# Setup, token weights and first self-attention of a two-layer decoder in one program without barriers

## The chip, the cores and the metric

The kernel runs on one NeuronCore of a Trainium2 chip. The metric is the device time of one execution in microseconds (us); less is better.

## The reference, cut to what matters

Two post-norm decoder layers work on x of 16 sequences x 128 tokens x 256 features. Each layer has a self-attention, a cross-attention and a feed-forward part, each followed by a residual sum and a layer norm. The change lies in the first self-attention, a mixture of local causal attention and attention over compressed tokens:

```python
q = rope(rmsnorm(x @ Wq + bq))                  # 16 heads of 128
w_cmp = softmax((x @ Wcmp + bcmp).reshape(C, 4)) # token weights, four tokens to an entry
entries = einsum("cr,crh->ch", w_cmp, x.reshape(C, 4, 256))
ck, cv = rope(rmsnorm(entries @ Wk + bk)), entries @ Wv + bv
lk, lv = rope(rmsnorm(x @ Wlk + blk)), x @ Wlv + blv
o = 0.5 * attend(q, top8(ck), cv) + 0.5 * causal(q, lk, lv)
x = layernorm(x + o @ Wo + bo)
```

## The kernel before

The kernel is a row of programs. Each opens a block with an instruction stream for every engine (SP, ACT, DVE, PE, POOL), and at its end frees its semaphores behind a barrier of all engines. Inside a program the engines meet by semaphores alone.

`setup` (from L152) is the first. SP and ACT both issue loads. SP: six small biases, half of x, the weights of the token logits, eight tables of cosines, sines and masks, then Wq and Wlk. ACT: the other half of x, the identity and the causal mask, then (behind a wait for DVE) three transfers that spread the biases over rows, then bq, blk, Wlv, Wk, Wv and Wo. DVE splits the biases into three bf16 parts and casts identity and mask. The big weights land behind the barrier, each with a semaphore of its own.

`l0_token_weights` (from L986) multiplies the whole of x by Wcmp (L1009), sums (L1010), and takes a softmax over four tokens, with two transposes on PE and one exponential on ACT. The result is `wcol`, one column for each sequence.

`l0_attention` (from L271) first loads two norm weights and the bias blv (L387, L388). DVE multiplies the tables by the norm weights (L762, L764), clears `cv` (L766) and makes a constant in `kT` (L768); PE waits for the last of these (`tables`) before its first product. Then sixteen passes follow, one for each sequence, as a software pipeline: every engine has a written order of pieces, each with a lag in passes, and the first passes are unrolled while the others run in a loop. In the first pass PE turns x (L460) and makes q0 to q3, k0 to k3, the entries, the compressed keys and v0 to v3 (L488); a piece q0 is a chunk of 512 columns in four products. DVE adds the biases (L790) as each chunk comes, then sums squares (L823) and applies the tables (L799, "cos_q"). `token_weights` (L831) scales the membership table by a column of `wcol`; it stands near the head of DVE's order, and the entries on PE wait for it. `output_bias` on PE uses the constant in `kT` and Wo at the start of the second pass.

Two banks of PSUM take the chunks in turn, so that PE may be at most two chunks ahead of DVE's additions.

Of the kernel before, what the change touches and what calls it, by code (L numbers as in the profile page):

```python
# [150 lines left out]
def setup(core, ahead):  # L151


    nc, A = core.nc, core.A
    rows = BIAS_LEN // P
    with ExitStack() as ctx:
        def sb(name, shape, dt=F32):
            return ctx.enter_context(nc.sbuf_tensor(name, shape, dt))

        causal_f = sb("causal_f", [P, P])  # L160
        whole = sb("bias_whole", [rows, P])
        rest = sb("bias_rest", [rows, 2, P])
        parts = sb("bias_parts", [rows, 3, P], BF16)
        sem = semaphores(nc, ctx)
        loaded, bias_in, made, spread = (sem("setup_" + n) for n in ("loaded", "bias_in", "made", "spread"))
        block = ctx.enter_context(nc.Block())

        half = B // 2

        @block.sync  # L170
        def _(sp):
            for name, n in BIASES:
                at = BIAS_AT[name] // P
                sp.dma_start(whole[at:at + n // P, :], A[name].rearrange("(a p) -> a p", p=P)).then_inc(bias_in, 16)
            sp.dma_start(core.x[:, 0:half, :], A["x"][0:half, :, :].rearrange("b p h -> p b h")).then_inc(loaded, 16)
            ahead.load_first(sp)
            ahead.load_query_key(sp)
            sp.wait_ge(loaded, 64)

        @block.scalar  # L180
        def _(act):
            act.dma_start(core.x[:, half:B, :], A["x"][half:B, :, :].rearrange("b p h -> p b h")).then_inc(loaded, 16)
            act.dma_start(core.ident[:, :], A["c_ident"]).then_inc(loaded, 16)
            act.dma_start(causal_f[:, :], A["c_causal"]).then_inc(loaded, 16)
            act.wait_ge(made, 6)
            for j in range(3):
                act.dma_start(core.bias_rows[j:j + 1, :].rearrange("o (a p) -> o a p", p=P),
                              parts[:, j, :]).then_inc(spread, 16)
            ahead.load_value_output(act)
            act.wait_ge(spread, 48)  # L190

        @block.vector
        def _(dve):
            dve.wait_ge(bias_in, 16 * len(BIASES))
            dve.tensor_copy(parts[:, 0, :], whole[:, :]).then_inc(made, 1)
            dve.wait_ge(made, 1)
            dve.tensor_tensor(rest[:, 0, :], whole[:, :], parts[:, 0, :], ALU.subtract).then_inc(made, 1)
            dve.wait_ge(made, 2)
            dve.tensor_copy(parts[:, 1, :], rest[:, 0, :]).then_inc(made, 1)
            dve.wait_ge(made, 3)  # L200
            dve.tensor_tensor(rest[:, 1, :], rest[:, 0, :], parts[:, 1, :], ALU.subtract).then_inc(made, 1)
            dve.wait_ge(made, 4)
            dve.tensor_copy(parts[:, 2, :], rest[:, 1, :]).then_inc(made, 1)
            dve.memset(core.bias_rows[:, :], 0.0).then_inc(made, 1)
            dve.memset(core.ones[:, :], 0.0).then_inc(made, 1)
            dve.wait_ge(made, 7)
            dve.memset(core.ones[0:3, :], 1.0)
            dve.wait_ge(loaded, 64)
            dve.tensor_copy(core.identb[:, :], core.ident[:, :])
            for j in range(4):  # L210
                dve.tensor_copy(core.causal[:, j, :], causal_f[:, :])
            dve.memset(core.neghalf[:, :], -0.5)

# [9 lines left out]
class AttentionWeights:  # L223


    def __init__(self, core, ctx):
# [3 lines left out]
        def sb(name, shape):  # L230
# [13 lines left out]
        self.tables = [(t[:, :], A[name]) for t, name in zip(self.cos + self.sin + [self.cmask, self.member],  # L244
                                                             ("c_cos", "c_cos", "c_cos_c", "c_sin", "c_sin", "c_sin_c",
                                                              "c_cmask", "c_member"))]

    def load_first(self, eng):

        eng.dma_start(self.cmp[:, :], self.A["L0_attn_Wcmp"].rearrange("h o -> (h o)").partition_broadcast(P)).then_inc(self.cmp_in, 16)  # L250
        eng.dma_start(self.cmp_bias[:, :], self.A["L0_attn_bcmp"].partition_broadcast(P)).then_inc(self.cmp_in, 16)
        for dst, src in self.tables:
            eng.dma_start(dst, src).then_inc(self.tables_in, 16)

    def load_query_key(self, eng):

        for dst, src, sem in zip(self.qkv, ("L0_attn_Wq", "L0_attn_Wlk"), self.qkv_in):
            eng.dma_start(dst[:, :, :], self.A[src].rearrange("(t p) n -> p t n", p=P)).then_inc(sem, 16)

    def load_value_output(self, eng):  # L260

        A = self.A
        for dst, src, sem in zip(self.bias, ("L0_attn_bq", "L0_attn_blk"), self.bias_in):
            eng.dma_start(dst[:, :], A[src].partition_broadcast(P)).then_inc(sem, 16)
        eng.dma_start(self.qkv[2][:, :, :], A["L0_attn_Wlv"].rearrange("(t p) n -> p t n", p=P)).then_inc(self.qkv_in[2], 16)
        for j, name in enumerate(("L0_attn_Wk", "L0_attn_Wv")):
            eng.dma_start(self.c[:, :, j * D:(j + 1) * D], A[name].rearrange("(t p) n -> p t n", p=P)).then_inc(self.comp_in, 16)
        eng.dma_start(self.o[:, :, :], A["L0_attn_Wo"].rearrange("(h p) n -> p h n", p=P)).then_inc(self.o_in, 16)


def l0_attention(core, wcol, weights):  # L271
# [3 lines left out]
    with ExitStack() as ctx:  # L275
# [11 lines left out]
        def count(name, per):  # L287
# [45 lines left out]

        proj = [ps(f"a0_p_proj{i}", [P, BANK]) for i in range(2)]
# [4 lines left out]
        p_o = ps("a0_p_o", [P, BANK])  # L339

        loaded, tables, blv_turned, bias_made, bias_up = (sem(n) for n in ("loaded", "tables", "blv_turned", "bias_made",
                                                                           "bias_up"))
        LOADS, TABLES = 3, 11
# [40 lines left out]
        @block.sync  # L384
        def _(sp):
            for j, name in enumerate(("L0_attn_qn_w", "L0_attn_kn_w")):
                sp.dma_start(wn[:, j, :], A[name].partition_broadcast(P)).then_inc(loaded, 16)  # L387
            sp.dma_start(y[0:NH, 0:D], A["L0_attn_blv"].rearrange("(h d) -> h d", d=D)).then_inc(loaded, 16)  # L388
            sp.wait_ge(loaded, 16 * LOADS)
            for j in range(3):  # L390
                sp.wait_ge(weights.qkv_in[j], 16)
            sp.wait_ge(weights.o_in, 16)

        @block.gpsimd
        def _(pool):
            for c in (tile_in, res_up, root_h, root_c, root_l):
                c.open(pool)

# [39 lines left out]
        def _(pe):  # L438
            for c in (work_made, proj_made, c_made, pT_made, cT_made, o_made):
                c.open(pe)  # L440
            pe.wait_ge(loaded, 16 * LOADS)
            pe.transpose(p_c[:, 0:NH], y[0:NH, 0:D], core.ident[0:NH, 0:NH]).then_inc(blv_turned, 1)
            pe.wait_ge(tables, TABLES)

            def output_bias():

                pe.wait_ge(weights.o_in, 16)
# [25 lines left out]
            def project(i, c):  # L473
                def run(b):
# [73 lines left out]
            def scores(g):  # L548
                def run(b):
# [4 lines left out]
                    bank = work[g % 2]  # L554
                    pe.matmul(bank[:, :], core.identb[:, :], core.causal[:, :, :].rearrange("p g k -> p (g k)"),
# [68 lines left out]
        def _(act):  # L624
            for c in (proj_read, heads_read, c_read, squared, k_normed, s_exp, l_exp, pT_read, cT_read):
                c.open(act)

# [38 lines left out]
            def compressed_up(b):  # L666
# [4 lines left out]
                act.copy(ckr[:, :], bank[:, 0:D])  # L671
                for h in range(G):
# [78 lines left out]
        def _(dve):  # L751
# [4 lines left out]
            dve.wait_ge(loaded, 16 * LOADS)  # L756
# [2012 lines left out]
```

## Time and profile before

| | us |
|---|---|
| median of 3 runs | 2869.99 (2867.95 to 2870.09) |
| the profiled execution, its own time | 2870.36 |
| its span, first to last instruction | 2868.6 |
| start of the first product of q0 in it | 42.46 |
| self-attention passes after that | until about 800 |

The profiled execution is the one from which all rows below come; its time is 1.8 us more than its span. Times in rows count from the first instruction. PE is TensorE, DVE VectorE, ACT ScalarE, POOL GpSimd, SP SyncE; a "q" behind a name (SPq) is the engine's issuing sequencer. In brackets behind a row of a timeline stands how long the engine was idle before it and what ended that.

### The profile page before, as it was taken

How to read it: one execution, taken by the hardware profiler on the slowest of the kernel's cores; microseconds unless marked ns; L12 is line 12 of the kernel's file. 1: busy time of each engine (PE TensorE's matmuls, PEld its weight loads, DVE VectorE, ACT ScalarE, POOL GpSimd, SP SyncE). 2: the span in 40 equal slices, each digit the busy share in tenths (PEclk: the TensorE clock that was granted, in tenths of full speed). 3: DMA queues.
4: the chain of work that ended last, by engine and by line, in shares of the span. 5: the costliest groups of instructions: out<-in, count | busy, mean ns of one | idle time of the engine just before them, and what ended most of it. 6: DMA issues, size and time to landing. Idle time of an engine off the chain costs nothing. (4 is left out here: it accounts for less than half of the span.)

```text
span 2868.6 us, 47135 instructions
## 1 busy us (share of the span) xinstructions
PE 2495.2 (87%) x16448; PEld 1584.8 (55%) x16594; DVE 1856.3 (65%) x3871; ACT 1519.2 (53%) x2784; POOL 442.0 (15%) x687
## 2 busy tenths in 40 slices
PE   3999999999976667777777699799979989999998
PEld 1676666767663334444444355455557755656555
DVE  5677878777757889999999512366657732223232
ACT  1566566565653689999999511366656621111110
POOL 1112121212110222222222100011113300000000
PEclk9999999999998798989999799899999989999999
DMA  5000000000000699999999700400000011111110
GB/s 190 1 1 0 0 0 0 0 0 0 0 8 30 115 203 175 188 180 178 183 184 182 153 0 0 140 1 1 1 5 14 11 41 49 40 59 38 60 41 29
DMA packets 512490, 179.54 MB, mean 63 GB/s; under 512 B 471300, under 2 KB 499200, under 8 KB 511296
## 3 DMA queue, kind: packets, MB, share of 16 engines
q1 hardware_dynamic: 507752, 169.52, 30.0%
q10 hardware_dynamic: 4568, 7.74, 0.7%
q8 instruction: 108, 1.77, 0.2%
q14 instruction: 62, 0.51, 0.1%
HBM read 57.54 MB, written 2.23 MB: 21 GB/s over the span
## 5 line engine op out<-in xcount | busy, mean ns | idle before, releaser
L1652 DVE TENSOR_SCALAR_CACHE_REDUCE x_row<-x_p_s,x_nsq 128x1024 f32<-128x1024 f32 x512 | 621.8, 1273 | 27.5 <-PE x_p_s L1428 27.5
L1521 ACT ACTIVATE x_ints<-x_row,x_nb 128x2048 uint16<-128x2048 f32 x256 | 511.7, 2000 | 42.6 <-DMA x_turned<-x_ints 22.7
L1428 PE MATMUL x_p_s<-x_kT,x_qz 128*128 128x512 bf16 x929 | 298.3, 409 | 143.6 <-DVE x_row L1652 134.8
L2599 DVE TENSOR_TENSOR f_h<-f_act_g,f_p_u 128x512 f32<-128x512 f32 (+1 forms) x132 | 90.8, 688 | 506.5 <-PE f_p_y L2501 485.1
L2544 ACT ACTIVATE f_act_g<-f_p_g 128x512 f32<-128x512 f32 (+1 forms) x132 | 78.8, 597 | 551.0 <-PE f_p_g L2489 551.0
L2489 PE MATMUL f_p_g<-f_xT,f_wg 128*128 128x512 f32 x528 | 252.2, 600 | 1.2 <-ACT f_xT L2528 1.2
L2489 PE MATMUL f_p_u<-f_xT,f_wu 128*128 128x512 f32 x528 | 249.2, 594 | 0.0
L2501 PE MATMUL f_p_y<-f_wd,f_h 128*128 128x256 f32 (+1 forms) x1056 | 249.0, 379 | 0.0
L2501 PEld LDWEIGHTS f_p_y<-f_wd,f_h 128*128 128x128 f32 (+1 forms) x1056 | 200.5, 190 | 82.2 <-issue 61.3
L1428 PEld LDWEIGHTS x_p_s<-x_kT,x_qz 128*128 128x128 bf16 x1024 | 72.4, 101 | 265.9 <-DVE x_row L1652 239.8
L420 POOL TENSOR_TENSOR a_rstd<-a_ssq,neghalf 128x16 f32<-128x16 f32 x32 | 125.9, 3935 | 518.3 <-DVE a_ssq L825 518.3
L1462 PEld LDWEIGHTS x_p_o<-x_vi,x_turned 128*128 128x128 f16 x4096 | 143.8, 98 | 86.3 <-DMA x_turned<-x_ints 17.9
L2095 ACT COPY s_eT<-sc_p_e 128x512 f32<-128x512 f32 x192 | 112.3, 585 | 135.1 <-PE sc_p_e L1985 135.0
L2489 PEld LDWEIGHTS f_p_u<-f_xT,f_wu 128*128 128x128 f32 x528 | 100.7, 191 | 128.4 <-issue 101.3
L1462 PE MATMUL x_p_o<-x_vi,x_turned 128*128 128x16 bf16 x4096 | 143.0, 170 | 16.1 <-DMA x_turned<-x_ints 16.1
L1555 POOL TENSOR_SCALAR x_nb<-x_low,x_hmin 128x1 f32<-128x1 f32 x256 | 74.4, 291 | 497.7 <-DVE x_row L1652 496.5
L1985 PE MATMUL sc_p_e<-ident,s_e 128*128 128x128 f32 x768 | 121.5, 281 | 28.1 <-ACT s_eT L2095 17.5
L2489 PEld LDWEIGHTS f_p_g<-f_xT,f_wg 128*128 128x128 f32 x528 | 99.7, 191 | 74.0 <-issue 66.4
L711 ACT ACTIVATE a_prob<-a_p_work,a_nbias,a_rqs 128x128 f32<-128x128 f32 x256 | 114.1, 462 | 37.5 <-DVE a_nbias L929 37.5
L488 PE MATMUL a_p_proj<-a_wq,a_xT 128*128 128x512 f32 x256 | 123.7, 608 | 0.5 <-ACT a_xT L632 0.5
L1985 PEld LDWEIGHTS sc_p_e<-ident,s_e 128*128 128x128 f32 x768 | 82.8, 141 | 74.6 <-issue 60.1
L604 PE MATMUL a_p_o<-a_wo,a_cT 128*128 128x256 f32 x512 | 120.9, 379 | 0.0
(337 smaller groups left out, 4634.4 us busy)
## 6 DMA issues: line engine op xcount, KB each, us to landing
f_share<-f_kept SPq DMA_DIRECT2D x32, 256.0 KB, 3.1
x_turned<-x_ints SPq DMA_TRANSPOSE x224, 4.8
f_share<-f_kept SPq DMA_DIRECT2D x16, 224.0 KB, 2.9
f_share<-f_kept SPq DMA_DIRECT2D x16, 192.0 KB, 2.8
f_wg<-in_L_ffn_w_dram SPq DMA_DIRECT2D x2, 1408.0 KB, 7.6
f_wu<-in_L_ffn_w_dram SPq DMA_DIRECT2D x2, 1408.0 KB, 8.5
f_wd<-in_L_ffn_w_dram SPq DMA_DIRECT2D x1, 2816.0 KB, 12.6
f_share<-f_kept SPq DMA_DIRECT2D x16, 160.0 KB, 2.5
```

Source lines behind the costliest of these rows:

```text
L420: pool.tensor_tensor(rstd[:, hs], ssq[:, hs], core.neghalf[:, 0:NH], ALU.pow).then_inc(root_h.sem, 1)
L488: mm = pe.matmul(proj[n % 2][:, :], xT[:, t, :], w_qkv[i][:, t, c * BANK:(c + 1) * BANK], start=(t == 0), stop=(t == KT - 1))
L604: mm = pe.matmul(p_o[:, 0:H], cT[g % 2][:, h, :], w_o[:, g * G + h, :], start=(g == 0 and h == 0), stop=(g == NG - 1 and h == G - 1))
L711: i = act.activation(prob[g % 2][:, h, :], work[g % 2][:, h * P:(h + 1) * P], ACT.Exp, bias=nbias[:, n:n + 1], scale=rqs[:, n:n + 1], accu ...
L1428: mm = pe.matmul(p_s[n % SLOTS][:, c * BANK:(c + 1) * BANK], qz[b % 2][:, par, a, :], kT[:, a, at:at + BANK], start=True, stop=True)
L1462: mm = pe.matmul(p_o[:, h * XD:(h + 1) * XD], turned[k][:, c, :].bitcast(F16), vi[:, c, h * XD:(h + 1) * XD], start=(c == 0), stop=(c == B ...
L1521: act.activation(ints[k][:, :], rows[k][:, :, :].rearrange("p s n -> p (s n)"), ACT.Exp, bias=nb[:, k:k + 1], scale=-1.0, accum_out=esum[: ...
L1652: dve.tensor_scalar(rows[k][:, half, :], p_s[n % SLOTS][:, :], nsq[:, b % 2, h:h + 1], HIGHEST, ALU.mult, ALU.min, accum_out=(low if half ...
L1985: mm = pe.transpose(s.p_e[:, j * P:(j + 1) * P], s.e[(b * s.PAIRS + g // 2) % 4][:, g % 2 * G + j, :], core.ident[:, :])
L2095: act.copy(s.eT[g % 4][:, :, :].rearrange("p g k -> p (g k)"), s.p_e[:, :]).then_inc(s.eT_up.sem, 1)
L2489: mm = pe.matmul(bank[q % 2][0:m, :], w[:, t, n * P:n * P + m], xT[b % 2][:, t, :], start=(t == 0), stop=(t == KT - 1))
L2501: mm = pe.matmul(p_y[j // 2][:, (j % 2) * H:(j % 2 + 1) * H], h[q % 2][0:m, j * P:(j + 1) * P], wd[0:m, n, :], start=(s == 0 and j % 2 == ...
```

## The change

`setup` and `l0_token_weights` are gone as programs, with their barriers; their work moves into `l0_attention`. SP issues nearly all loads, in order of use; ACT issues the identity, blv, the six small biases and the causal mask. The clearing of `cv` moves from DVE to POOL and the constant in `kT` from DVE to ACT. The token logits are made by sixteen multiply-and-sum instructions of 256 columns ahead of the first pass. The other pieces stand in the first pass, behind a test that holds only there: on DVE `token_logits` before the addition of q2, `split_biases` with the casts before q3, `token_shares` before k0, `scale_tables` before cos_q; on PE `turn_logits` before the products of q2 and `turn_weights` before those of k0; on ACT the exponential and the spreading of the biases before the squares of q. In every pass DVE's `token_weights` now comes behind k1 and no longer near the head. Scratch tiles are laid into tiles that the first pass uses later.

```diff
-def setup(core, ahead):
...
-def l0_token_weights(core, wcol, weights):
...
         @block.sync
         def _(sp):
+            part = B // 2
+            for lo in (0, part):
+                sp.dma_start(core.x[:, lo:lo + part, :], A["x"][lo:lo + part, :, :].rearrange("b p h -> p b h")).then_inc(x_in, 16)
+            sp.dma_start(weights.cmp[:, :], A["L0_attn_Wcmp"].rearrange("h o -> (h o)").partition_broadcast(P)).then_inc(weights.cmp_in, 16)
+            sp.dma_start(weights.cmp_bias[:, :], A["L0_attn_bcmp"].partition_broadcast(P)).then_inc(weights.cmp_in, 16)
+            sp.dma_start(w_qkv[0][:, :, :], A["L0_attn_Wq"].rearrange("(t p) n -> p t n", p=P)).then_inc(weights.qkv_in[0], 16)
+            sp.dma_start(bias[0][:, :], A["L0_attn_bq"].partition_broadcast(P)).then_inc(weights.bias_in[0], 16)
+            sp.dma_start(w_qkv[1][:, :, :], A["L0_attn_Wlk"].rearrange("(t p) n -> p t n", p=P)).then_inc(weights.qkv_in[1], 16)
             for j, name in enumerate(("L0_attn_qn_w", "L0_attn_kn_w")):
-                sp.dma_start(wn[:, j, :], A[name].partition_broadcast(P)).then_inc(loaded, 16)
-            sp.dma_start(y[0:NH, 0:D], A["L0_attn_blv"].rearrange("(h d) -> h d", d=D)).then_inc(loaded, 16)
-            sp.wait_ge(loaded, 16 * LOADS)
+                sp.dma_start(wn[:, j, :], A[name].partition_broadcast(P)).then_inc(norms_in, 16)
+            for tab, name in ((cq, "c_cos"), (sq_tab, "c_sin"), (ck_tab, "c_cos"), (sk_tab, "c_sin"), (cc, "c_cos_c"), (sc_tab, "c_sin_c"),
+                              (cmask, "c_cmask"), (member, "c_member")):
+                sp.dma_start(tab[:, :], A[name]).then_inc(weights.tables_in, 16)
+            sp.dma_start(bias[1][:, :], A["L0_attn_blk"].partition_broadcast(P)).then_inc(weights.bias_in[1], 16)
+            for j, name in enumerate(("L0_attn_Wk", "L0_attn_Wv")):
+                sp.dma_start(w_c[:, :, j * D:(j + 1) * D], A[name].rearrange("(t p) n -> p t n", p=P)).then_inc(weights.comp_in, 16)
+            sp.dma_start(w_qkv[2][:, :, :], A["L0_attn_Wlv"].rearrange("(t p) n -> p t n", p=P)).then_inc(weights.qkv_in[2], 16)
+            sp.dma_start(w_o[:, :, :], A["L0_attn_Wo"].rearrange("(h p) n -> p h n", p=P)).then_inc(weights.o_in, 16)
...
+            pool.memset(core.neghalf[:, :], -0.5).then_inc(half_ready, 1)
+            pool.memset(cv[:, :, :], 0.0).then_inc(cleared, 1)
+            pool.wait_ge(half_ready, 1)
+            pool.wait_ge(x_in, 32)
...
-            pe.wait_ge(loaded, 16 * LOADS)
-            pe.transpose(p_c[:, 0:NH], y[0:NH, 0:D], core.ident[0:NH, 0:NH]).then_inc(blv_turned, 1)
-            pe.wait_ge(tables, TABLES)
+            pe.wait_ge(ident_in, 16)
+            pe.wait_ge(blv_in, 16)
+            pe.transpose(p_blv, y[0:NH, 0:D], core.ident[0:NH, 0:NH]).then_inc(blv_turned, 1)
...
+                    if isinstance(b, int) and b == 0 and (i, c) == (0, 2):
+                        turn_logits()
+                    if isinstance(b, int) and b == 0 and (i, c) == (1, 0):
+                        turn_weights()
...
+            for b in range(B):
+                product = dve.tensor_tensor_reduce(out=slots[b], in0=core.x[:, b, :], in1=weights.cmp[:, :], scale=1.0, scalar=0.0,
+                                                   op0=ALU.mult, op1=ALU.add, accum_out=logit[:, b:b + 1])
...
+            def spread_biases():
+                act.wait_ge(split, 6)
+                for j in range(3):
+                    act.dma_start(core.bias_rows[j:j + 1, :].rearrange("o (a p) -> o a p", p=P),
+                                  parts[:, j, :]).then_inc(spread, 16)
...
             def biased(j, c):
                 def run(b):
+                    if isinstance(b, int) and b == 0 and (j, c) == (0, 2):
+                        token_logits()
+                    if isinstance(b, int) and b == 0 and (j, c) == (0, 3):
+                        split_biases()
+                    if isinstance(b, int) and b == 0 and (j, c) == (1, 0):
+                        token_shares()
...
-            pipeline(dve, [("query_scale", 1), ("token_weights", 0), ("norm1", 2), ("norm2", 2), ("q0", 0), ("sparse", 1),
+            pipeline(dve, [("query_scale", 1), ("norm1", 2), ("norm2", 2), ("q0", 0), ("sparse", 1),
...
-                      ("sparse_arg", 1), ("max1", 1), ("q3", 0), ("prob0", 1), ("sparse_prob", 1), ("k0", 0), ("k1", 0),
+                      ("sparse_arg", 1), ("max1", 1), ("q3", 0), ("prob0", 1), ("sparse_prob", 1), ("k0", 0), ("k1", 0), ("token_weights", 0),
...
-            setup(core, weights)
-            l0_token_weights(core, wcol, weights)
             l0_attention(core, wcol, weights)
```

## Rows read from the trace of the kernel before

**Rows 1.** Busy time of each engine in one stretch of the loop of passes

```profile
core 0: us, PE busy (x) PEld busy (x) DVE busy (x) ACT busy (x) POOL busy (x), PEclk, DMA share, GB/s
100.00:200.00 100.00, 98.68 (x525) 69.33 (x526) 77.60 (x219) 60.88 (x170) 19.91 (x12) 1.00 0.00 1
```

**Rows 2.** Timeline of the first 43 us: start, duration, engine, line, what

```profile
7.12 0.21 DVE L195 CAST bias_parts<-bias_whole 12x128 bf16<-12x128 f32 x1 [7.12 <-DMA bias_whole<-in_L_xattn_bp_dram]
...
8.25 0.21 DVE L203 CAST bias_parts<-bias_rest 12x128 bf16<-12x128 f32 x1
...
9.30 2.83 ACTq L187 DMA_DIRECT2D bias_rows<-bias_parts  x3
...
10.08 0.23 DVE L209 CAST identb<-ident 128x128 bf16<-128x128 f32 x1 [0.49 <-DMA x_res<-in_x_dram]
10.22 0.63 DVE L211 CAST causal<-causal_f 128x128 bf16<-128x128 f32 x4
...
18.42 4.43 DVE L1009 TENSOR_TENSOR w_prod<-x_res,w_wcmp 128x4096 f32<-128x4096 f32 x1 [7.54 <-PEq L109]
...
28.13 0.28 DVE L1014 TENSOR_REDUCE w_stat<-w_turned 16x32 f32<-16x128 f32 x1 [0.55 <-PE w_turned L1035]
...
29.16 0.27 DVE L1019 TENSOR_REDUCE w_stat<-w_grown 16x32 f32<-16x128 f32 x1 [0.44 <-ACT w_grown L1029]
...
29.84 0.28 DVE L1021 TENSOR_TENSOR w_grown<-w_grown,w_stat 16x128 f32<-16x128 f32 x1
...
30.57 0.17 DVE L1023 COPY token_weights<-w_back 128x16 f32<-128x16 f32 x1 [0.45 <-PE w_back L1037]
...
37.21 0.29 DVE L762 TENSOR_TENSOR a_cos_q<-a_cos_q,a_rotk 128x128 f32<-128x128 f32 x1 [6.47 <-DMA a_y<-in_L_attn_blv_dram]
...
38.23 0.29 DVE L764 TENSOR_TENSOR a_sin_c<-a_sin_c,a_rotk 128x32 f32<-128x32 f32 x2
...
38.98 2.23 DVE L768 TENSOR_SCALAR a_kT<-a_p_c 128x2048 f32<-128x2048 f32 x1
41.24 0.24 DVE L831 TENSOR_SCALAR a_wsel<-a_member,token_weights 128x32 f32<-128x32 f32 x1
...
42.46 9.29 PE L488 MATMUL a_p_proj<-a_wq,a_xT 128*128 128x512 f32 x16 [0.51 <-ACT a_xT L632]
```

**Rows 3.** Short stretches: the last two columns are the DMA engines' share and rate

```profile
0.00:2.00 2.00, 0.00 (x0) 0.00 (x0) 0.00 (x0) 0.00 (x0) 0.19 (x4) 1.00 0.04 6
...
4.00:6.00 2.00, 0.00 (x0) 0.00 (x0) 0.00 (x0) 0.00 (x0) 0.00 (x0) 1.00 1.06 353
...
10.00:12.00 2.00, 0.00 (x0) 0.00 (x0) 0.81 (x6) 0.00 (x0) 0.00 (x0) 1.00 1.06 269
...
22.00:26.00 4.00, 0.00 (x0) 0.00 (x0) 3.96 (x2) 0.00 (x0) 0.00 (x0) 1.00 1.01 426
...
36.00:38.00 2.00, 0.28 (x1) 0.18 (x1) 0.79 (x6) 0.00 (x0) 0.00 (x0) 1.00 1.06 369
```

**Rows 4.** DMA queues from 30 to 42 us (packets, MB, share); q10 is ACT's, q1 SP's

```profile
q10 hardware_dynamic: 2708, 3.05, 70.4%
q1 hardware_dynamic: 320, 0.14, 4.1%
```

**Rows 5.** Timeline of the first pass: DVE's additions of q0, q2, k0, then cos_q

```profile
46.24 0.69 DVE L790 TENSOR_TENSOR a_rawq<-a_p_proj,a_bias_q 128x512 f32<-128x512 f32 x1 [4.76 <-PE a_p_proj L488]
...
50.07 0.69 DVE L790 TENSOR_TENSOR a_rawq<-a_p_proj,a_bias_q 128x512 f32<-128x512 f32 x1 [1.02 <-PE a_p_proj L488]
...
53.50 0.69 DVE L790 TENSOR_TENSOR a_rawk<-a_p_proj,a_bias_k 128x512 f32<-128x512 f32 x1 [1.02 <-PE a_p_proj L488]
...
59.45 2.28 DVE L799 TENSOR_TENSOR a_rotq<-a_rawq,a_cos_q 128x2048 f32<-128x2048 f32 x1
```

**Rows 6.** The one multiply-and-sum form of the trace, all passes: busy us, mean ns

```profile
L837 DVE CUSTOM_DVE_ANT_0 a_csq<-a_ckr 128x128 f32<-128x128 f32 x16 | 4.9, 307 | 0.0
```

**Rows 7.** PE's stretches around its first idle time: busy, then granted clock

```profile
68.00:69.00 1.00, 0.06 (x1) 1.00 0.00 0
...
70.50:71.00 0.50, 0.00 (x0) 0.75 0.00 0
71.00:71.50 0.50, 0.17 (x1) 0.50 0.00 0
```

More of the change, by code:

```diff
@@ L148, in bias @@
         return self.bias_rows[:, at:at + (dict(BIASES)[name] - lo if n is None else n)]
-def setup(core, ahead):
[L154 to L212, printed above, removed]
@@ L671, in compressed_up @@
                 act.copy(ckr[:, :], bank[:, 0:D])
+                if isinstance(b, int) and b == 0:
+                    act.wait_ge(cleared, 1)
                 for h in range(G):
@@ L766, in _ @@
-            dve.memset(cv[:, :, :], 0.0).then_inc(tables, 1)
-            dve.wait_ge(blv_turned, 1)
-            dve.tensor_scalar(kT[:, :, :], bcast(p_c[:, 0:NH], [P, NH, D]), 0.5, None,
-                              ALU.mult).then_inc(tables, 1)
-            dve.wait_ge(tables, TABLES)
+            dve.memset(core.bias_rows[:, :], 0.0).then_inc(split, 1)
+            dve.memset(core.ones[:, :], 0.0).then_inc(ones_clear, 1)
+            dve.wait_ge(ones_clear, 1)
+            dve.memset(core.ones[0:3, :], 1.0).then_inc(ready, 1)
@@ new lines, in _ @@
+            dve.wait_ge(weights.cmp_in, 32)
+            dve.wait_ge(x_in, 32)
+            slots = [t[:, k * H:(k + 1) * H] for t in (sq, raw[0]) for k in range(NH * D // H)]
+            for b in range(B):
+                product = dve.tensor_tensor_reduce(out=slots[b], in0=core.x[:, b, :], in1=weights.cmp[:, :], scale=1.0, scalar=0.0,
+                                                   op0=ALU.mult, op1=ALU.add, accum_out=logit[:, b:b + 1])
+            product.then_inc(logit_up, 1)
+            dve.wait_ge(logit_up, 1)
@@ new lines, in _, with scale_tables @@
+            dve.tensor_scalar(logit, logit, weights.cmp_bias[:, 0:1], None, ALU.add).then_inc(logit_up, 1)
+            def scale_tables():
+                dve.wait_ge(norms_in, 32)
+                dve.wait_ge(weights.tables_in, 16 * 8)
+                for j, (cos, sin) in enumerate(((cq, sq_tab), (ck_tab, sk_tab), (cc, sc_tab))):
+                    w = wn[:, min(j, 1), :]
+                    dve.tensor_tensor(cos[:, :], cos[:, :], w, ALU.mult)
+                    for lo, hi in ((0, ROPE // 2), (ROPE // 2, 0)):
+                        scaled = dve.tensor_tensor(sin[:, lo:lo + ROPE // 2], sin[:, lo:lo + ROPE // 2],
+                                                   w[:, hi:hi + ROPE // 2], ALU.mult)
+                scaled.then_inc(tables, 1)
@@ new lines, in split_biases @@
+            def split_biases():
+                dve.wait_ge(parts_in, 16 * len(BIASES))
+                dve.tensor_copy(parts[:, 0, :], whole).then_inc(split, 1)
+                dve.wait_ge(split, 2)
+                dve.tensor_tensor(rest[:, 0, :], whole, parts[:, 0, :], ALU.subtract).then_inc(split, 1)
+                dve.wait_ge(split, 3)
+                dve.tensor_copy(parts[:, 1, :], rest[:, 0, :]).then_inc(split, 1)
+                dve.wait_ge(split, 4)
+                dve.tensor_tensor(rest[:, 1, :], rest[:, 0, :], parts[:, 1, :], ALU.subtract).then_inc(split, 1)
+                dve.wait_ge(split, 5)
+                dve.tensor_copy(parts[:, 2, :], rest[:, 1, :]).then_inc(split, 1)
+                dve.wait_ge(ident_in, 16)
+                dve.tensor_copy(core.identb[:, :], core.ident[:, :]).then_inc(ready, 1)
+                dve.wait_ge(causal_in, 16)
+                for j in range(4):
+                    dve.tensor_copy(core.causal[:, j, :], causal_f).then_inc(ready, 1)
@@ L795, in run @@
                 def run(b):
+                    if isinstance(b, int) and (b, j) == (0, 0):
+                        scale_tables()
+                        dve.wait_ge(tables, 1)
                     dve.wait_ge(raw_up.sem, raw_up.of(b, NG * (j + 1)))
@@ L828, in token_weights @@
             def token_weights(b):
+                if isinstance(b, int) and b == 0:
+                    dve.wait_ge(weight_turned, 1)
+                    dve.wait_ge(weights.tables_in, 16 * 8)
+                    dve.tensor_copy(wcol[:, :], p_weight).then_inc(token_up, 1)
+                    dve.wait_ge(token_up, 1)
                 dve.wait_ge(c_made.sem, c_made.of(b - 1, ENT))
```

136 lines of the change are left out of this document (61 added, 75 removed).

## The prediction

> **What bounds the kernel now.** I read the profile in four steps: the busy shares by stretch, the timeline of the first 100 us, the DMA rates in short stretches, and the timeline of the first pass. The shares show the passes of the first self-attention bound by PE, which is busy 98.7 of 100 us there [rows 1], as in the six stretches after that one, up to 800 us. An earlier start of the passes is therefore an earlier end of them, one for one, and the later programs begin behind them at a barrier. The timeline shows what the start is made of [rows 2]. The first product of q0 starts at 42.46 us, and until then no engine is the limit for long: DVE waits 7.54 us at the first barrier, works from 18.42 to 30.74 on the token weights, waits 6.47 us for blv, whose load was issued only behind the second barrier, and then for 4 us prepares tables and the constant for which PE waits. This is a chain of latencies. Under it the loads run without a break from 2 us [rows 3], so that everything is in SBUF when the first product starts.
>
> **The change part by part.** The first question is when q0 can start without the two barriers, and this is now a question of bytes. In SP's order come x (2.10 MB), Wcmp (0.13), Wq (2.10), bq (1.05), Wlk (2.10), norms and tables (0.46), blk (1.05), Wk and Wv (0.26), Wlv and Wo (2.10 each), all worked out from the shapes in the code; ACT adds 0.14 beside them. Data starts to move at 2 us; before, at 4 to 6 us, 353 GB/s moved, with tables under way at 10 to 12 us 269, with both queues on large rows 426, and at 36 to 38 us 369 [rows 3]. This last rate is that of one queue: from 30 to 42 us ACT's queue moved 3.05 MB and SP's 0.14 [rows 4].
>
> x and ACT's part, 2.24 MB, take 6.3 us at 353 and 8.3 at 269, so x lands between 8.3 and 10.3; I take 9.5, near the slow end, because a load is done only when its slowest engine is. Wcmp takes 0.4 more, and Wq 4.9 us at 426 or 5.7 at 369. I take the one-queue rate: 9.5 + 0.4 + 5.7 = 15.6, q0 at 15.7, and the first product 42.46 - 15.7 = **26.8 us earlier**. The ends are 8.3 + 0.3 + 4.9 = 13.5, and 10.3 + 0.5 + 7.8 (Wq at 269) = 18.6: 29.0 and 23.9.
>
> The Trainium skill speaks of just this choice (DMA: Bandwidth & Descriptors, section "Issuing engines are not separate DMA queues"): DMAs of all engines run on the same 16 DMA engines, and issuing from several saves only issue time. By that rule one queue would run at 426, and Wq would land 0.8 us sooner. The rows, 369 against 426, only partly agree, and the sum keeps 369.
>
> Next, what must be done before q0 and what hides it. POOL's copy, PE's turning of x and ACT's copy need x alone; before they took from 41.2 to 42.46, and 1.3 us fit between 9.5 and 15.7. The clearing of cv fits into the 0.5 us between two rows of DVE (38.5 to 38.98), and the constant took 2.23 us [rows 2]; on POOL and ACT, at three times these prices, both are still over before Wq lands. Without the wait for Wq the 2.23 would be on the path. ACT's issues ahead of it are nine short ones. On DVE the logits take sixteen instructions. The nearest has half the columns and took 0.31 us [rows 6]; the other 128 columns cost 0.14 at 4.43 us for 4096 [rows 2], and with the reading of the sum I take 0.48 each, 7.7 us from 9.9 to 17.6. At twice 0.31 they end at 19.8. DVE's first addition comes 3.8 us after q0 starts (46.24 - 42.46 [rows 5]), at 19.5, so they cost nothing or 0.3. Behind the logits on DVE are only these additions.
>
> Then come the pieces inside the first pass, which I follow from DVE's addition of q2 to that of k0: 3.43 us before (53.50 - 50.07 [rows 5]). All of them are on the path, because k0 on PE waits for `turn_weights`, this for `token_shares`, and this stands behind the split and q3 on DVE. The addition of q2 comes 0.4 later than before relative to q0, for PE turns the logits first, a small transpose of some 0.4 us (from logit row to maximum 0.55 passed, waiting included [rows 2]). Its maximum and subtraction (half of them hidden in waits for PE) come ahead of it. From there: the addition 0.69; the split 1.34 (7.12 to 8.46) and the casts 0.77 (10.08 to 10.85) [rows 2]; q3 0.69; the shares 0.96 (29.16 to 30.12); the second transpose 0.4; four products and their latency 1.87 (the pitch of chunks is 3.43 / 2 = 1.72). That is 6.72 in place of 3.43, **3.3 us lost, 3.7 with the 0.4**. From k0 to cos_q are added the copy and scaling of the token weights, 0.17 + 0.24 and a wait, 0.5, and the nine table products, 37.21 to 38.52, 1.3 [rows 2]. Together **5.5 us**. ACT's three spreading transfers occupied it for 2.83 us [rows 2]; they start with the end of the split, 0.8 + 0.7 us before q3 is added, so ACT squares q 1.4 us late. This is covered by the later k1: DVE sums the squares only behind k1, 3.5 us later than before.
>
> One more loss: PE idles from q3's products to k0, some 4.85 - 1.87 = 3.0 us. Before, it idled 3 us from 68.1 on, and the granted clock fell to 0.5, 1.2 GHz, at 70.75, ahead of its next product [rows 7]. Whether it falls here is open. A cold start costs what it cost q0 to q2: 7.61 us from the first product to the addition of q2, where three chunks at 1.72 are 5.15 [rows 2, 5]. Bounds 0 and 2.4; I take half, 1.2.
>
> Later loads: at 369 GB/s blk lands 4.66 MB behind Wq, at 28.2, and the addition of k0 comes at 15.7 + 8.0 + 6.7 = 30.4. This slack of 2.2 us is the smallest; bq lands 2.8 us after Wq and is wanted 3.8 after. Wlk, tables and Wlv have 3 us or more, and Wo lands near 38, as early as before, with its use some 50 us from the start. All are thus at no cost; below 369 blk is late first.
>
> The same page (section "Specifications") gives rows of at least 512 bytes as the condition for full rate, and tables of sines and masks have 256 and 128. This speaks against putting them ahead of blk; the trace agrees in kind with its 269 while tables moved. At 269 the 0.46 MB would take 0.5 us more, inside the 2.2.
>
> In the loop only `token_weights` moves: 0.24 us of DVE come later in the order, in front of the maximum for the third group. PE has 1.3 us of idle time in 100 and DVE 22 [rows 1], so the later place is hidden by DVE's idle time; fully exposed it would be 0.24 x 15 = 3.6 us.
>
> The sum: 26.8 - 5.5 - 1.2 = 20.1 us. The profiled execution's own 2870.4 less 20.1 is 2850.3. The median of the runs lies 0.4 below that execution, so I predict **2850.0 us**.
>
> **The rivals.** (A) The loads become the bound. If the queue runs at 269 GB/s throughout, Wq lands at 18.5 and blk 17.3 us later at 35.8, 2.6 after the addition of k0 could come. The gain is 23.9 - 5.5 - 2.6 = 15.8, less a cold start: about 2855. For it speaks that small rows stand in the middle of the queue; against it the 369 of one queue alone. (B) The reordered `token_weights` costs its full 3.6 us in the loop: 2853.6. Against it speaks DVE's idle share. (C) Slower: one queue carries far less than ACT's did. The place is again the addition of k0. From k0 to cos_q are 5.95 us [rows 5] and 1.8 added, so that cos_q starts at its old 59.45 if blk lands at 51.7. With 9.1 MB up to blk, moving from 2 us, that is 183 GB/s; below this the kernel is slower. At 150 blk lands at 62.7, eleven us too late, 2881. In the rows nothing moves large rows so slowly. (D) The change does what it says and the gain is absorbed later, by a wait tied to the start: about 2868. No load after the first pass is tied to it, and behind the passes stand barriers.
>
> **How the numbers follow.** The forecast has 0.74, A 0.11, B 0.06, D 0.05, C 0.04. The forecast's own range is, at the early end, 29.0 - 5.5 = 23.5 gained, 2846.5, and at the late end 23.9 - 5.5 - 2.4 = 16.0, 2854.0. Both ends leave out that waits between engines are added in a row; I widen to 2845 and 2858, which takes in A and B and leaves out C, D and a tail. A measurement of this kernel can tell about 0.2%, 5.7 us, from no change. Faster 0.91 (forecast, A, B), same 0.05 (D), slower 0.04 (C).
>
> **What would show it.** Right: first product of q0 near 15.7, released by the load of Wq and not by ACT's copy of x; DVE done with the logits before its addition of q0; PE waiting about 3 us for the shares ahead of k0; cos_q near 38 to 39, and the passes' PE share unchanged. Wrong: an addition on DVE waiting for bq or blk; a first x later than 10.3; PE idle in the loop ahead of the entries; or a gap on DVE or ACT that no semaphore explains while the queues are full.

## The result, and the profile after

The changed kernel took 2852.69 us (median of 5 runs, 2848.08 to 2855.46), the kernel before on the same chip 2867.95 (5 runs, 2863.16 to 2870.09). The ratio is 0.9947, with an interval of 0.9932 to 0.9961: about 15 us faster, where 2850.0 was predicted. The profiled span fell from 2868.6 to 2850.9 us, by 17.7.

The timeline of the changed kernel's first 55 us answers to [rows 2, 5]; columns as there.

```profile
8.50 3.30 SPq L319 DMA_DIRECT2D a_cos_k<-in_c_cos_dram  x1
9.92 0.40 POOL L343 COPY a_xb<-x_res 128x256 f32<-128x256 f32 x1 [8.22 <-DMA x_res<-in_x_dram]
...
11.39 0.43 DVE L752 CUSTOM_DVE_ANT_0 a_sq<-x_res,w_wcmp 128x256 f32<-128x256 f32 x1 [7.10 <-DMA w_bcmp<-in_L_attn_bcmp_dram]
11.74 0.08 DVE L752 DVE_READ_ACCUMULATOR2_ANT a_half<- 128x1 f32 x1
11.74 0.42 DVE L752 CUSTOM_DVE_ANT_0 a_sq<-x_res,w_wcmp 128x256 f32<-128x256 f32 x1
...
16.39 5.51 PE L445 MATMUL a_p_proj<-a_wq,a_xT 128*128 128x512 f32 x8 [5.33 <-DMA a_wq<-in_L_attn_Wq_dram]
...
17.04 0.23 DVE L756 TENSOR_SCALAR a_half<-a_half,w_bcmp 128x16 f32<-128x16 f32 x1
...
20.18 0.69 DVE L831 TENSOR_TENSOR a_rawq<-a_p_proj,a_bias_q 128x512 f32<-128x512 f32 x1 [2.90 <-PE a_p_proj L445]
...
23.77 0.69 DVE L831 TENSOR_TENSOR a_rawq<-a_p_proj,a_bias_q 128x512 f32<-128x512 f32 x1 [0.64 <-PE a_p_proj L445]
...
28.01 0.20 PE L392 MATMUL a_p_o<-ident,a_half 16*128 16x16 f32 x1 [2.57 <-DVE a_half L787]
...
30.16 0.69 DVE L831 TENSOR_TENSOR a_rawk<-a_p_proj,a_bias_k 128x512 f32<-128x512 f32 x1 [2.30 <-PE a_p_proj L445]
...
37.80 2.29 DVE L843 TENSOR_TENSOR a_rotq<-a_rawq,a_cos_q 128x2048 f32<-128x2048 f32 x1
...
49.69 0.47 PE L470 MATMUL a_p_c<-ident,a_crot 128*128 128x128 f32 x1 [4.62 <-DVE a_crot L904]
...
51.88 8.24 PE L403 MATMUL a_p_o<-a_wo,a_kT 128*128 128x256 f32 x32
```

The first product of q0 starts at 16.39 and was released by the load of Wq, after 5.33 us of idle PE: the loads are the bound up to there. On the way from 16.39 to k0 PE waits once, for the shares of the token weights, 2.57 us. No addition of q or k waits for bq or blk; blk was issued at 21.22 and landed 6.4 us later, at 27.6.

The short stretches of the changed kernel answer to [rows 3], and the last row to [rows 1].

```profile
8.00:10.00 2.00, 0.23 (x1) 0.12 (x1) 0.00 (x0) 1.74 (x1) 0.08 (x1) 1.00 0.75 219
...
12.00:15.00 3.00, 0.00 (x0) 0.00 (x0) 3.00 (x19) 0.00 (x0) 0.00 (x0) 1.00 1.02 434
...
18.00:20.00 2.00, 2.00 (x4) 0.73 (x3) 0.00 (x0) 0.00 (x0) 0.00 (x0) 1.00 1.01 426
...
34.00:36.00 2.00, 1.64 (x7) 0.81 (x6) 1.97 (x4) 0.32 (x4) 0.59 (x1) 1.00 1.09 387
...
100.00:200.00 100.00, 99.14 (x518) 68.64 (x518) 77.82 (x218) 60.64 (x169) 21.71 (x13) 1.00 0.00 1
```

One queue moves 426 to 434 GB/s here, as much as two did before. It moves 387 from 34 to 36 us, where only Wo is left. The difference goes with the size of the rows: from 12 to 20 us SP's queue moved 3.42 MB in 449 packets, mostly rows of 8 KB, and Wo comes in rows of 1 KB.

```profile
q1 hardware_dynamic: 449, 3.42, 101.3%
```

Ahead of Wq's landing there is one dip, 219 GB/s at 8 to 10 us (291 in the two us behind), where x ends and the 130 KB of Wcmp and its bias come. In the loop PE is as busy as before, 99.1 against 98.7 of 100 us.

The last rows are those of the sixteen residual sums, of x after its normalization, and of x after the next program, the cross-attention (count, shortest, median, longest ns, first and last start); the fourth is the kernel before's row of that program.

```profile
L1000 DVE TENSOR_TENSOR a_y<-a_p_o,x_res x16: 424/425/425, 111.4 to 831.6; 128x256 f32<-128x256 f32 x16
...
L1015 DVE TENSOR_SCALAR x_res<-a_y,a_mv,a_ln_r x16: 411/414/804, 113.7 to 833.7; 128x256 f32 x14, 128x256 f32<-128x256 f32 x2
L1593 POOL TENSOR_SCALAR x_res<-x_y,x_mv,x_ln_r x16: 1234/1236/1240, 1031.8 to 1611.3; 128x256 f32<-128x256 f32 x16
...
L1599 POOL TENSOR_SCALAR x_res<-x_y,x_mv,x_ln_r x16: 1231/1232/1237, 1050.4 to 1629.7; 128x256 f32<-128x256 f32 x16
```

Before, the first two of these rows ran from 132.2 to 853.2 and from 134.8 to 855.3. So the start is 20.8 us earlier at the first sum, and the end of the passes is 21.6 us earlier (855.3 - 833.7). From there to the end of the span are 2017.2 us, before 2013.3: 4 us of the lead are not in the span of this execution. 3.0 of them are gone when the cross-attention first writes x (1031.8 - 833.7 = 198.1 us behind the passes, before 1050.4 - 855.3 = 195.1).

### The profile page after: what moved, and what is told of

It reads as the page before. It is cut to its first block and busy times, and to the rows that moved or that the text cites. A ratio compares the mean times of both kernels' runs of the same rounds, so it can differ in the third digit from the quotient of the medians.

```text
span 2850.9 us, 47269 instructions
## 1 busy us (share of the span) xinstructions
PE 2514.6 (88%) x16594; PEld 1584.3 (56%) x16594; DVE 1849.6 (65%) x3898; ACT 1521.9 (53%) x2785; POOL 443.8 (16%) x689
## 5 line engine op out<-in xcount | busy, mean ns | idle before, releaser
L1422 PE MATMUL x_p_s<-x_kT,x_qz 128*128 128x512 bf16 x1024 | 320.0, 408 | 132.0 <-DVE x_row L1646 127.5
L2089 ACT COPY s_eT<-sc_p_e 128x512 f32<-128x512 f32 x192 | 112.4, 585 | 134.9 <-PE sc_p_e L1979 134.8
```

What stands on the lines that cost most here:

```text
L1422: mm = pe.matmul(p_s[n % SLOTS][:, c * BANK:(c + 1) * BANK], qz[b % 2][:, par, a, :], kT[:, a, at:at + BANK], start=True, stop=True)
L2089: act.copy(s.eT[g % 4][:, :, :].rearrange("p g k -> p (g k)"), s.p_e[:, :]).then_inc(s.eT_up.sem, 1)
```

## The experiments

In what follows "the end of the passes" is the last start of the row of x above (L1015 here, another line in some kernels), "q0" its first product, and "cos_q" the start of that row on DVE (before 59.45, changed 37.80). A diff whose lines name loads gives their order in words; the others are cut to the lines that matter.

**The changed kernel again.** No edit.

> The changed kernel once more. First theory: the first pass is the same to 0.3 us (first product of q0 at 16.4, first cos_q at 37.8, last layer norm of the passes at 833.7), and the 17.7 us by which the span became shorter, where the passes end 21.6 earlier, are chance of the later programs: from the end of the passes to the end of the span this run differs by 1 to 4 us from the 2017 of the first profile. Rival: the later programs are slower for a reason that the change brings, and then they again take 2017 +- 0.5, with before at 2013.

2851.98 us (4 runs), the kernel before 2870.95 (19 runs) on that chip: 0.9938 (0.9921 to 0.9954). q0 at 16.80, end of the passes 834.3, span 2849.8, and 2015.5 us between these two. The gain is real and of the same size; the first pass is 0.4 to 0.6 us later than in the first profile, a little more than the 0.3 expected. Of the 4 us behind the passes 2 are left here, but the first stretch of them, up to the cross-attention's first x at 1033.0, takes 198.7 us again, where the kernel before took 195.1. So the theory (chance) holds for the rest only, and the rival for this stretch.

**One program, the old loads.** The programs stay merged; the loads go back to two queues in their old order. Nothing holds ACT's large loads any more. In the kernel before no barrier held them but ACT's wait for the split biases, with its three spreading transfers: they were issued from 12.16 us on, ahead of the first barrier and after x had landed (by 10.08 [rows 2]):

```profile
12.16 0.66 ACTq L264 DMA_DIRECT2D a_bias_q<-in_L_attn_bq_dram  x1
```

```diff
 # SP
+small biases; x, lower half; Wcmp, bcmp; eight tables; Wq; Wlk; norms
-x; Wcmp, bcmp; Wq; bq; Wlk; norms; tables; blk; Wk, Wv; Wlv; Wo
 # ACT
+x, upper half; ident; causal; blv; bq; blk; Wlv; Wk, Wv; Wo
-ident; blv; small biases; causal
```

> The programs are merged, but the loads go out on two queues in the order of before. Theory of the prediction (the first product waits for bytes ahead of Wq): about 7 MB move before Wq is in, so q0 starts at 20 to 22 instead of 16.4, cos_q at 42 to 43, and the time is 4 to 6 us above that of the changed kernel, still 13 to 17 us below before: merging is worth three quarters. Rival (order and the one queue make the gain, merging little): q0 not before 30, and at most 6 us below before.

2866.85 us (10 runs), 0.9981 (0.9972 to 0.9991): nearly the whole gain was gone, some 15 us where 4 to 6 had been expected. q0 started at 33.17, and the end of the passes was 852.6, 2.7 us before that of the kernel before. The timeline of this kernel:

```profile
8.04 3.98 SPq L316 DMA_DIRECT2D a_cos_c<-in_c_cos_c_dram  x1
...
18.37 1.58 SPq L317 DMA_DIRECT2D a_wq<-in_L_attn_Wq_dram  x1
...
20.87 0.40 POOL L339 COPY a_xb<-x_res 128x256 f32<-128x256 f32 x1 [19.18 <-DMA x_res<-in_x_dram]
...
33.17 6.56 PE L441 MATMUL a_p_proj<-a_wq,a_xT 128*128 128x512 f32 x8 [11.16 <-DMA a_wq<-in_L_attn_Wq_dram]
```

Its DMA issues, with KB and time from issue to landing, and its queues from 12 to 18 us (packets, MB, share; q10 is ACT's, q1 SP's):

```profile
x_res<-in_x_dram ACTq DMA_DIRECT2D x1, 1024.0 KB, 5.9
x_res<-in_x_dram SPq DMA_DIRECT2D x1, 1024.0 KB, 18.1
...
q10 hardware_dynamic: 287, 2.22, 88.3%
q1 hardware_dynamic: 287, 0.29, 13.8%
```

The two halves of x are alike, but SP's took 18.1 us and ACT's 5.9. The queue rows say why: in these 6 us both queues moved 287 packets, but ACT's were nearly all rows of 8 KB (bq, blk, Wlv) and SP's rows of 1 KB (x), so ACT's queue had 2.22 of the 2.51 MB. In these 6 us the engines were busy mostly with what was not wanted yet. The Trainium skill says that a DMA engine changes between its queues packet by packet (DMA: Bandwidth & Descriptors, section "Queues, rings and completion order"); the 287 and 287 agree. The second effect is on SP itself: an issue that took 0.43 to 0.67 us before took up to 3.98, so that Wq was issued at 18.37 in place of 8.60.

**The order alone.** Three programs and both barriers as before; all loads in the new order on SP, the small biases, norms and blv on ACT.

```diff
 # setup, SP
-small biases; x, lower half; Wcmp, bcmp; tables; Wq; Wlk
+x, both halves; Wcmp, bcmp; Wq; bq; Wlk; tables; blk; Wk, Wv; Wlv; Wo
 # l0_token_weights, ACT
-ahead.load_value_output(act)
```

> The three programs with their barriers stay; only the loads go on one queue in the new order (norm weights and blv on ACT's queue, where they were on SP's). Theory: the wait chain through two barriers and the late load of blv stays, q0 starts between 39 and 43, and the time is within 3 us of before. Rival (order makes the gain): q0 at 30 or earlier, 12 us or more below before.

2874.99 us (10 runs), 1.0014 (1.0005 to 1.0024), with an end of the passes at 861.3, 6.0 us later than before. This was missed. The timeline of this kernel:

```profile
8.50 3.65 SPq L255 DMA_DIRECT2D a_sin_k<-in_c_sin_dram  x1
...
22.64 1.40 SPq L260 DMA_DIRECT2D a_wo<-in_L_attn_Wo_dram  x1
24.94 4.43 DVE L1023 TENSOR_TENSOR w_prod<-x_res,w_wcmp 128x4096 f32<-128x4096 f32 x1 [14.06 <-PEq L109]
```

SP's issues stand ahead of its barrier, and from sin_k on the first five took 2.1 to 3.7 us each, so that Wo was issued only at 22.64. DVE thus waits 14.06 us at the first barrier, where it waited 7.54 [rows 2], and starts the token weights 6.5 us later. With the barrier behind all these issues, the new order gains nothing.

**The old loads, held.** The kernel of one program and old loads, with one wait more, so that ACT's large loads are issued only when x is there, as they were, by another wait, in the kernel before.

```diff
             act.dma_start(y[0:NH, 0:D], A["L0_attn_blv"]...).then_inc(blv_in, 16)
+            act.wait_ge(x_in, 32)
             for j, name in enumerate(("L0_attn_bq", "L0_attn_blk")):
```

> The merged programs with the two queues of before, ACT's large loads held until x is in SBUF. Theory after the unheld run (there the second queue's rows of 8 KB took the DMA engines from SP's rows of 1 KB, and x landed at 20.8 instead of 9.9): held, x lands at 9 to 11 and Wq near 19 to 20, as in the kernel before; q0 starts at 19 to 21, cos_q at 40 to 43, the time is 2 to 6 us above that of the changed kernel. Rival (two queues as such are at fault, or merging is worth little): q0 not before 28, and at most 8 us below before.

2858.03 us (5 runs), 0.9963 (0.9950 to 0.9977). Timeline, then the DMA issue of SP's half of x:

```profile
8.51 0.43 SPq L317 DMA_DIRECT2D a_wq<-in_L_attn_Wq_dram  x1
...
10.54 0.40 POOL L339 COPY a_xb<-x_res 128x256 f32<-128x256 f32 x1 [8.85 <-DMA x_res<-in_x_dram]
...
22.28 6.38 PE L441 MATMUL a_p_proj<-a_wq,a_xT 128*128 128x512 f32 x8 [10.60 <-DMA a_wq<-in_L_attn_Wq_dram]
```

```profile
x_res<-in_x_dram SPq DMA_DIRECT2D x1, 1024.0 KB, 7.8
```

PE's row behind its stall ahead of k0 (stretch, length, PE busy, granted clock, DMA share, GB/s):

```profile
36.00:38.00 2.00, 2.00 (x4) 0.51 1.09 387
```

The one wait brings x from 20.8 back to 10.5, and Wq is issued at 8.51. So it was ACT's loads in flight that held x up. What stays is the order: Wq stands behind the tables and shares the engines with ACT's loads, and q0 comes 5.9 us after that of the changed kernel. That, and cos_q at 46.09, are later than expected. The stall ahead of k0 is as long here as in the changed kernel (2.56 and 2.57 us), but here the granted clock fell behind it, and the sixteen products of k took 8.62 us in place of 7.13; in the unheld run they took 8.71. The end of the passes is 841.4, between 855.3 and 833.7. Put in this order, the program without barriers, ACT's loads held, is worth 13.9 of the 21.6 us, and the one queue in order of use the other 7.7, of which 5.9 stand at q0 and some 1.5 are the clock at k0. Alone, the first without the hold has 2.7, and the second loses 6.0.

**Token weights back at DVE's head.** From the second pass on, `token_weights` stands where it stood before.

```diff
-pipeline(dve, [("query_scale", 1), ("norm1", 2), ...
+pipeline(dve, [("query_scale", 1), ("token_weights", 0), ("norm1", 2), ...
```

> From the second pass on token_weights stands near the head of DVE's order again; the first pass stays as changed. Theory: nothing but the place of 0.24 us in DVE's idle time changes, the first to the last residual sum of the passes take 720.2 us as in the changed kernel, within 0.3. Rival (the later place costs or gives in every pass): 720.2 changes by 0.8 to 3.6 us.

One execution, 2851.12 us. The row of the residual sums:

```profile
L1000 DVE TENSOR_TENSOR a_y<-a_p_o,x_res x16: 424/425/426, 112.1 to 832.3; 128x256 f32<-128x256 f32 x16
```

From first to last are 720.2 us, in the changed kernel also 720.2 (831.6 - 111.4). The place in the order costs nothing.

**No stall ahead of k0.** The split of the biases and the casts come ahead of DVE's first addition, where it is idle; PE takes the second transpose behind k3; the token weights of the first pass come behind k3 on DVE.

```diff
 # biased, DVE
-    if b == 0 and (j, c) == (0, 3): split_biases()
+    if b == 0 and (j, c) == (0, 0): split_biases()
 # products, PE
-    if b == 0 and (i, c) == (1, 0): turn_weights()
 # entries, PE
+    if b == 0: turn_weights()
```

> The changed kernel with the splitting of the biases and the casts ahead of the addition of q0, where DVE was idle for 2.9 us, the second transpose on PE behind k3 and the first scaled token weights on DVE behind k3. Theory (the pieces between q2 and k0 are on the path for what they take): PE goes from q3 to k0 without a stall at about 25.5, 2.6 us earlier; then blk, which lands at 27.6, is late first, k0 is added at 27.7 and cos_q starts at 35 to 35.5, 2.3 to 2.8 us earlier; the time falls by about 2.5 us. Rival (the stall was hidden, the squares of q or the tables set cos_q): cos_q within 0.5 us of 37.8.

2843.07 us (5 runs; before 2868.00), 0.9910 (0.9895 to 0.9924). It is faster than the kernel before, and by its ratio and its end of the passes faster than the changed kernel too, which ran on other chips. Its timeline:

```profile
26.51 7.03 PE L445 MATMUL a_p_proj<-a_wk,a_xT 128*128 128x512 f32 x16
28.43 0.69 DVE L831 TENSOR_TENSOR a_rawk<-a_p_proj,a_bias_k 128x512 f32<-128x512 f32 x1 [0.16 <-PE a_p_proj L445]
...
36.07 2.29 DVE L843 TENSOR_TENSOR a_rotq<-a_rawq,a_cos_q 128x2048 f32<-128x2048 f32 x1
...
49.10 7.07 PE L403 MATMUL a_p_o<-a_wo,a_kT 128*128 128x256 f32 x32
```

PE goes from q to k without the stall of 2.57 us. cos_q is 1.73 us earlier, less than expected: the first eight products took 6.64 us here and 5.51 in the changed kernel (second addition of q at 23.17, there 21.94). In both kernels the first of them follow each other every 0.85 us and later ones every 0.43, while the row of the granted clock reads 1.00; what slows them, and for how long, the rows don't show. The end of the passes is 4.0 us earlier, 829.7. The rest of that came further on: the output bias takes 7.07 us here and 8.24 in the changed kernel. The following rows are PE's alone, first of the changed kernel and then of this one (stretch, length, PE busy, granted clock, DMA share, GB/s):

```profile
25.50:28.00 2.50, 0.00 (x0) 1.00 1.05 401
28.00:30.50 2.50, 2.49 (x7) 1.00 1.01 426
...
47.00:49.00 2.00, 0.00 (x0) 0.60 0.00 0
...
51.00:53.00 2.00, 2.00 (x9) 0.50 0.03 8
```

```profile
36.00:38.00 2.00, 1.64 (x5) 0.53 1.06 378
...
50.00:53.00 3.00, 3.00 (x16) 1.00 0.00 0
```

In the changed kernel the idle 25.5 to 28 us did not lower the clock, but the idle stretch of 4.62 us up to 49.69 did, to 0.5 or 1.2 GHz, and the output bias ran into it. In this kernel the clock is at 1.00 there. It fell earlier, to 0.53 at 36 to 38 us, which cost the path nothing: at cos_q this kernel is 1.73 us ahead of the changed one, and at the first product of the second pass (47.95 against 49.69) 1.74.

**One sequence of x first.** On top of the last: 0.13 MB of x, Wq and bq ahead of the rest of x, blk ahead of the tables, logits behind q3, ACT's constant behind its copy of x.

```diff
-x (two halves); Wcmp, bcmp; Wq; bq; Wlk; norms; tables; blk
+x[0]; Wq; bq; x[1:8]; x[8:16]; Wcmp, bcmp; Wlk; blk; norms; tables
```

> Beside what the kernel without the stall does, the first sequence of x, Wq and bq are loaded ahead of the rest of x, blk ahead of the tables; the logits are made behind q3, and the constant in kT behind ACT's copy of x. Theory (the start is a question of bytes ahead of Wq): 2.4 MB in place of 4.5, q0 starts at 9 to 10, 6.5 to 7.5 us earlier. Then Wlk, at 7.6 MB, is late: k0 on PE starts near 21.6, and DVE's logits end about when k0 can be added, at 24.5; cos_q at 33.5 to 35, 3 to 4 us earlier than in the changed kernel, and the time falls by as much. Rival (something else than the load of Wq holds q0, as ACT's constant, the identity or blv): q0 not before 13.

2849.93 us (5 runs), 0.9937 (0.9924 to 0.9950). The timeline of this kernel:

```profile
5.84 6.06 SPq L314 DMA_DIRECT2D w_wcmp<-in_L_attn_Wcmp_dram  x1
...
9.90 0.26 PE L386 MATMUL a_p_o<-ident,a_y 16*128 16x16 f32 x1 [9.90 <-DMA a_y<-in_L_attn_blv_dram]
...
12.42 0.43 SPq L316 DMA_DIRECT2D a_wk<-in_L_attn_Wlk_dram  x1
...
24.80 5.37 PE L450 MATMUL a_p_proj<-a_wk,a_xT 128*128 128x512 f32 x8 [4.74 <-DMA a_wk<-in_L_attn_Wlk_dram]
```

q0 started at 11.29, 5.1 us before that of the changed kernel, but cos_q at 37.46, 0.34 before it. The small row of blv on ACT's queue now came only at 9.9, and behind it the turn of x. Then the issue of Wcmp took 6.06 us, so Wlk was issued at 12.42, landed at 24.6 and PE waited 4.74 us for it. The end of the passes, 833.6, is that of the changed kernel, though the first residual sum, at 108.9, came 2.5 us before its 111.4. These 2.5 us went in the last pass: from the fifteenth sum to the sixteenth it took 35.93 us, in the changed kernel 33.41, and the granted clock in it fell to 0.54, where it stayed at 1.00 there.

**Wq between the halves of x.** On top of "no stall": a half of x, Wcmp, Wq, the other half, bq, Wlk, blk, then norms and tables; the second eight logits behind the split.

```diff
-x[0:8]; x[8:16]; Wcmp, bcmp; Wq; bq; Wlk; norms; tables; blk
+x[0:8]; Wcmp, bcmp; Wq; x[8:16]; bq; Wlk; blk; norms; tables
```

> The kernel without the stall, with Wq loaded between the halves of x (the second half of the logits behind the split of the biases) and blk ahead of the tables. Theory (q0 starts when the bytes ahead of Wq are in): 1 MB less ahead of it, q0 at 13.5 to 14.5; the second half of x lands near 16.5, DVE ends the logits near 19.5 and adds q0 then; k0 on PE at 25 to 26, cos_q 0.8 to 2.5 us earlier than the 36.1 of the kernel without the stall. Rival (SP's issues are held up behind the queue, as with one sequence of x first, where Wlk was issued at 12.4): Wlk lands after 25.5, cos_q is at 36 or later, and nothing is won.

2844.15 us (6 runs), 0.9920 (0.9907 to 0.9933). The timeline of this kernel:

```profile
3.71 6.55 SPq L314 DMA_DIRECT2D a_bias_q<-in_L_attn_bq_dram  x1
...
14.89 6.64 PE L448 MATMUL a_p_proj<-a_wq,a_xT 128*128 128x512 f32 x8 [5.77 <-DMA a_wq<-in_L_attn_Wq_dram]
...
27.60 0.69 DVE L843 TENSOR_TENSOR a_rawk<-a_p_proj,a_bias_k 128x512 f32<-128x512 f32 x1 [0.87 <-DMA a_bias_k<-in_L_attn_blk_dram]
...
34.65 2.29 DVE L855 TENSOR_TENSOR a_rotq<-a_rawq,a_cos_q 128x2048 f32<-128x2048 f32 x1
```

q0 at 14.89 is 1.6 us earlier than in "no stall", cos_q 1.4, and at the addition of k0 blk is what is waited for. But the passes end at 829.6 (there 829.7), and the medians can't be told apart. The 1.3 us went in the last pass: from the first sum to the fifteenth both took 686.7 us, from there to the sixteenth 34.72 here and 33.41 there. In this last pass the granted clock fell here (to 0.57 at 805.6 to 809.6 us) and stayed at 1.00 there. What makes it fall is open.

## Why the prediction was right, point by point

The lead at cos_q came out at 21.65 us (59.45 - 37.80), where the steps gave 20.1. By its terms:

| step | predicted | measured |
|---|---|---|
| q0 starts earlier | 26.8 | 42.46 - 16.39 = 26.07 |
| first product to addition of q2 | -0.4 | 7.61 - 7.38 = +0.23 |
| addition of q2 to that of k0 | -3.3 | 3.43 - 6.39 = -2.96 |
| addition of k0 to cos_q | -1.8 | 5.95 - 7.64 = -1.69 |
| cold clock at k0 | -1.2 | 0 |
| sum | 20.1 | 21.65 |

- **Loads to Wq.** The place was right, the two sizes behind it erred against each other. The rate of one queue was not 369 but 426 to 434 GB/s. The 369 were Wo's, in packets of some 1.1 KB (3.05 MB in 2708 [rows 4]), and one queue moves 387 at Wo in the changed kernel too: the prediction read as the rate of one queue what was the rate of small rows. That the choice of the issuing engine leaves the rate alone is what the Trainium skill says (DMA: Bandwidth & Descriptors, section "Issuing engines are not separate DMA queues"), which the prediction had weighed and left; the 426 of two queues and the 426 to 434 of one agree. But x landed at 9.9 in place of 9.5, and the dip to 219 GB/s cost the rest: Wq landed at 16.24, not 15.6.
- **Logits.** They started at 11.39 and not 9.9, because DVE waited for the bias of Wcmp, which the prediction had let arrive with x. One takes 0.42 us, the next starts 0.35 after it, and the reading of the sum (0.08) lies beside the next one. So they took 5.6 us and not 7.7, and were done at 17.0; the addition of q0 came at 20.18. They cost nothing, as predicted.
- **First pass.** PE stood 2.57 us for the shares (predicted about 3.0), and "no stall" took this away. From the first product to q2 it took no longer but less, in spite of the transpose; the second addition of q came 5.55 us after the first product, before 5.89. The slow first products, which the prediction calls a cold start, stand in a stretch where the granted clock reads 1.00 before and after.
- **Clock.** The prediction left open whether it would fall at k0 and took half the price. It did not fall at k0 (1.00 behind the stall, and k's products took 7.13 us, also in the two runs with the same first pass), but behind the same stall in the two runs with the old loads it did, at some 1.5 us. The rows don't show what decides this, so that the term came out at 0 was not foreseen. Ahead of the second pass the clock stayed low for longer: 0.85 us there (8.24 against 7.39 for the output bias), which is the difference between 21.65 at cos_q and 20.8 at the first sum. The end of the passes has 0.8 us more than the first sum, for another reason: it lies wholly in the last pass (34.29 us before, 33.41 in the changed kernel), in which the granted clock fell before (to 0.72 at 823.3 to 827.3 us) and not in the changed kernel.
- **Behind the passes.** 21.6 us are in hand at the end of the passes, 17.7 in the span. The prediction let the later programs follow one for one and had no term for this. The 3.0 us that go up to the cross-attention's first x are no chance: this stretch took 197.9 to 198.7 us in the five profiled executions with the stall ahead of k0, 196.2 or 196.3 in the three kernels built on "no stall", and 195.1 and 195.2 in the two with three programs, though the code there is the same. The granted clock differs in it (40 to 60 us behind the passes 0.83 in the changed kernel, 0.92 and 0.91 before); that the clock is the cause is not shown. From there to the end all ten took 1815.5 to 1819.1 us. So the total came out nearer to 2850.0 than its parts: a lead 1.5 us larger than summed stands against 3 us lost behind the passes, and five executions of the changed kernel differ by 7.4 us in total time. That far the agreement is luck.

Of the rivals, (A) is refuted: blk landed at 27.6, 2.6 us ahead of its addition. (B) by the run with the token weights at the head. (C) by the rate. (D), the whole gain absorbed, by the end of the passes and the total; 3 of the 21.6 us were absorbed, not by a load. What the prediction had not seen at all is how the two parts of the change hang together: it costed the order and the missing barriers as one sum, and the runs show that one alone gains 2.7 us, the other alone loses 6.0, and both gain 21.6. My expectations for those two runs failed for this reason: they took an issue for 0.43 us and two queues for two fair shares of the rate. It was not tried whether small rows alone, without 8 KB rows beside them, cause the long issues, nor what is left when the tables go to another engine's queue.

## What to carry to other kernels

A wait that is there for something else may be what holds back large loads (here ACT's wait for the split biases); when it moves, put the loads in order of use on one queue, or hold the late ones by a wait on the first data. Count the issuing engine's time when much is outstanding on its queue, and put nothing urgent (a barrier, a weight) behind a long row of issues there. And read the gain at the place where it should arise, the first product and the end of the stage, before the total.

## What the runs showed of the hardware

- Issues took longer when much was outstanding on their queue. A table's issue took 0.43 us with little ahead of it, and 2.1 to 3.7 behind x, Wq, bq and Wlk; the longest was 6.55 us. It occupies the engine: nothing behind it on SP went out.
- Two filled queues share by packets, not by bytes: 287 and 287 in 6 us, but 2.22 and 0.29 MB.
- The rate of a queue went with its rows and not with the number of queues: 426 to 434 GB/s with rows of 8 KB on one queue or two, 369 to 387 with Wo's rows of 1 KB.
- Behind one and the same idle stretch of PE in the first pass, 2.56 or 2.57 us, the granted clock stayed at 1.00 in three profiled executions and fell to 0.5 in two. In the changed kernel it fell within a stretch of 4.62 us ahead of the second pass.
- The granted clock read 1.00 while the first products of the first pass followed each other every 0.85 us, and later ones every 0.43 (changed kernel).
